# Moving p's sums, the pd parts and GpSimd's side work between the four stages of a Runge-Kutta step

## The edit

VectorE sums p's stage terms one place earlier each: the second stage input's term at the head of the third stage, the third's behind `find_own` there, the fourth's ahead of the tanh differences in the fourth stage; `add_x1` takes the place before `find_known` in the fourth stage. ScalarE makes all three p parts in the first stage; GpSimd adds the drive to all of them there, and `find_moved` is there too. The slots of the background are set anew.

```diff
-        XG_AT, HI_AT, LO_AT = [3, 6], [5, 8], [9, 13]
-        TURN_AT, ROW_SQ_AT, MEAN_AT, ROW_AT, RMS_AT = [6, 7, 8, 9], 14, 17, 18, 18
+        XG_AT, HI_AT, LO_AT = [5, 5], [6, 7], [6, 9]
+        TURN_AT, ROW_SQ_AT, MEAN_AT, ROW_AT, RMS_AT = [6, 7, 8, 9], 14, 16, 18, 18
-        QK_ADD_AT, V_ADD_AT = [22, 23, 33, 34], [46, 47]
-        HEAD_ROOT_AT, HEAD_NORM_AT = [26, 30, 38, 42], [29, 33, 41, 45]
-        HEADS_AT = [23, 23, 23, 24, 24, 25, 25, 25, 26, 26, 27, 27, 27, 28, 29, 29,
-                    34, 34, 34, 35, 35, 35, 36, 36, 37, 38, 38, 39, 39, 41, 41, 41]
-        QT_AT, KT_AT, QT_COPY_AT, KT_COPY_AT = [31, 32, 34, 35], [44, 45, 46, 47], [38, 39], [48, 49]
-        DRIVE_AT, LASTS = [12, 13, 15, 19], KT_COPY_AT[1] + 1
+        QK_ADD_AT, V_ADD_AT = [22, 22, 33, 34], [49, 50]
+        HEAD_ROOT_AT, HEAD_NORM_AT = [25, 29, 41, 45], [29, 33, 45, 49]
+        HEADS_AT = [23, 23, 23, 23, 24, 25, 25, 25, 26, 26, 26, 26, 27, 27, 27, 27,
+                    34, 34, 34, 35, 35, 35, 35, 36, 37, 37, 37, 37, 41, 41, 41, 41]
+        QT_AT, KT_AT, QT_COPY_AT, KT_COPY_AT = [31, 32, 34, 35], [46, 47, 50, 51], [38, 39], [53, 54]
+        DRIVE_AT, LASTS = [13, 15, 19, 29], KT_COPY_AT[1] + 1
...
                 if s == 0:
                     split_p(t, 1)
                     split_p(t, 2)
+                    split_p(t, 3)
                     keep_p(t)
-                if s == 1:
-                    split_p(t, 3)
...
             def stage0(t):
                 n = STAGES * t
+                background(n)
                 if t:
                     clip_q(t)
...
-                background(n)
                 tanh_change(n, 0)
...
             def stage2(t):
                 n = STAGES * t + 2
-                if t:
-                    add_x1(t - 1)
+                add_to_p(t, 1)
                 add_to(base[:, 3, :], q1[:, :], GAIN[3][0], pd_part[:, 3, :])...
                 background(n)
                 tanh_change(n, 0)
                 tanh_change(n, 1)
                 find_own(n)
-                add_to_p(t, 1)
+                add_to_p(t, 2)
                 find_known(n)
...
             def stage3(t):
...
-                add_to_p(t, 2)
+                add_to_p(t, 3)
                 background(n)
                 tanh_change(n, 0)
                 tanh_change(n, 1)
                 find_own(n)
-                add_to_p(t, 3)
+                if t:
+                    add_x1(t - 1)
                 find_known(n)
...
                 if s == 0:
                     add_drive(t, 1)
                     add_drive(t, 2)
-                if s == 1:
                     if t:
                         find_moved(t)
                     add_drive(t, 3)
```

## The program it belongs to

```python
def _derivative(q, p, drive, coupling, bias):
    i_couple = jnp.tanh(q) @ coupling.T
    dq = q - q ** 3 / 3.0 - p + drive + i_couple + bias
    dp = EPSILON * (q + ALPHA - BETA * p)
    return (dq, dp)

def _rk4_step(q, p, drive, coupling, bias):
    dq1, dp1 = _derivative(q, p, drive, coupling, bias)
    dq2, dp2 = _derivative(q + 0.5 * DT * dq1, p + 0.5 * DT * dp1, drive, coupling, bias)
    dq3, dp3 = _derivative(q + 0.5 * DT * dq2, p + 0.5 * DT * dp2, drive, coupling, bias)
    dq4, dp4 = _derivative(q + DT * dq3, p + DT * dp3, drive, coupling, bias)
    ...
    return (q_next, p_next)      # both clipped to +-20
...
x = x + trace of q over 64 steps, starting at q = p = cond
x = x + attention(rmsnorm(x) * (1 + scale(cond)) + shift(cond)),  16 heads, q and k normed per head
```

## The kernel as it stood

| | before |
|---|---|
| median of 3 runs | 491.5 us |
| the profiled execution, its own time | 490.62 us |
| span of its slowest core | 489.1 us |
| PE busy | 443.1 us (91%) |
| DVE busy | 424.5 us (87%) |
| ACT busy | 326.5 us (67%) |
| POOL busy | 302.9 us (62%) |
| chain that ended last | PE 35%, DVE 22%, POOL 16%, issue 16%, ACT 7% |

### One profiled run, no edit

The page is one execution under the profiler, slowest core; times in us unless marked ns, Lnnn a source line. Parts: engine busy times, 40 slices in busy tenths (PEclk is TensorE's granted clock), DMA queues, the critical chain, the costliest instruction groups (busy, mean ns, idle before and its releaser), DMA issues.

```text
span 489.1 us, 22590 instructions; the slowest of 8 cores (486.8 to 489.1 us)
## 1 busy us (share of the span) xinstructions
PE 443.1 (91%) x6496; PEld 338.2 (69%) x6496; DVE 424.5 (87%) x2637; ACT 326.5 (67%) x1723; POOL 302.9 (62%) x634
## 2 busy tenths in 40 slices
PE   0498999999999999999999999999999956799995
PEld 0497777777777777677777776777777745467773
DVE  2899999999999999999999999999999914799961
ACT  1457775678878877687778777868767743465641
POOL 1348874467867786776678677867885755032443
PEclk9999999555555565555555555555555569799999
DMA  7970000000020001001100200020002002514441
GB/s 168 341 272 3 3 5 3 24 4 3 4 68 3 3 19 54 3 4 47 24 2 5 68 3 5 2 68 3 4 3 68 3 20 61 158 69 149 131 152 64
DMA packets 10411, 25.60 MB, mean 52 GB/s; under 512 B 1712, under 2 KB 1712, under 8 KB 9904
## 3 DMA queue, kind: packets, MB, share of 16 engines
q1 hardware_dynamic: 9712, 23.60, 16.1%
q10 hardware_dynamic: 576, 0.56, 0.3%
HBM read 15.77 MB, written 8.39 MB: 49 GB/s over the span
## 4 chain that ended last, share of the span: by engine, by line
PE 35%; DVE 22%; POOL 16%; issue 16%; ACT 7%; DMA 2%; POOLq 1%; ACTq 0%; DVEq 0%; SPq 0%
PE psum L532 9%; PE psum L544 9%; PE psum L650 5%; DVE psum L1052 4%; POOL head_rms L1337 4%; DVE tanh_delta L1075 4%; DVE stage_out L1033 3%; POOL p_state L1314 3%; PE psum L607 3%; POOL pd_part L1309 3%; DVE known L1113 3%; PE psum L459 2%; ACT tanh_f L814 2%; DVE base L1052 2%; ACT qk_sq L750 2%
## 5 line engine op out<-in xcount | busy, mean ns | idle before, releaser
L544 PE MATMUL psum<-tanh_delta,coup_hi 128*128 128x16 f16 x4096 | 152.0, 175 | 7.6 <-DVE tanh_delta L1075 2.7
L544 PEld LDWEIGHTS psum<-tanh_delta,coup_hi 128*128 128x128 f16 x4096 | 129.8, 104 | 18.3 <-DVE tanh_delta L1075 11.7
L814 ACT ACTIVATE tanh_f<-stage_out 128x32 f32<-128x32 f32 x384 | 72.8, 227 | 67.2 <-DVE stage_out L1033 63.4
L544 PEld LDWEIGHTS psum<-tanh_moved,coup_lo 128*128 128x128 f16 x1000 | 60.2, 124 | 74.2 <-issue 63.4
L1033 DVE TENSOR_TENSOR stage_out<-psum,known 128x32 f32<-128x32 f32 x512 | 86.1, 191 | 6.8 <-PE psum L544 1.5
L1327 POOL TENSOR_TENSOR pd_part<-p_part,drive 128x64 f32<-128x64 f32 x192 | 59.3, 322 | 51.4 <-ACT p_part L800 50.8
L544 PE MATMUL psum<-tanh_moved,coup_lo 128*128 128x16 f16 x1000 | 76.0, 187 | 2.0 <-DVE stage_out L1033 1.7
L532 PE MATMUL psum<-wqkv_lo,xg_hi 128*128 128x512 f32 (+1 forms) x114 | 75.4, 691 | 0.0
L532 PE MATMUL psum<-wqkv_hi,xg_lo 128*128 128x512 f32 (+1 forms) x125 | 73.9, 640 | 0.0
L532 PE MATMUL psum<-wqkv_hi,xg_hi 128*128 128x512 f32 (+1 forms) x132 | 72.8, 617 | 0.0
L1052 DVE SCALAR_TENSOR_TENSOR psum<-stage_out,psum 128x64 f32<-128x64 f32 x320 | 65.4, 222 | 0.3 <-issue 0.2
(11 more groups left out here) (147 smaller groups left out, 918.0 us busy)
## 6 DMA issues: line engine op xcount, KB each, us to landing
v_scratch<-v_row SPq DMA_DIRECT2D x16, 256.0 KB
x_all<-v_scratch SPq DMA_DIRECT2D x8, 512.0 KB, 4.4
wqkv_f<-w_qkv SPq DMA_DIRECT2D x1, 3072.0 KB, 24.1
x_all<-x_T SPq DMA_DIRECT2D x4, 512.0 KB, 24.5
wemb_f<-w_emb SPq DMA_DIRECT2D x1, 2048.0 KB, 16.1
x_scratch<-x_row SPq DMA_DIRECT2D x8, 256.0 KB
x_in<-x_scratch SPq DMA_DIRECT2D x8, 256.0 KB, 4.8
out<-wemb_f SPq DMA_DIRECT2D x8, 256.0 KB, 4.5
```

Source lines behind the costliest of these rows:

```text
L544: mm = pe.matmul(ps_chunk(chunk), w[:, k, chunk * P:(chunk + 1) * P], x[:, k, :], start=(anew and k == 0 and chunk % 2 == 0), stop=(k == C ...
L814: act.activation(tanh_of(n)[:, half], stage_in(n)[:, half], ACT.Tanh, scale=to_q[s]).then_inc(tanh_f32_ready, 1)
```

## On the chip

Run time went down by 1.3%.

The kernel takes 484.65 us (median of six runs, 483.63 to 485.32) against 491.01 us for the kernel before (median of six runs): ratio 0.9866, 95% interval 0.9851 to 0.9881. The profiled execution took 484.0 us, its slowest core spanned 482.5 us (489.1 before).

What follows compares the result with a forecast made beforehand. It took VectorE, about 95% busy in the steps, and TensorE as nearly full, with late p lengthening steps. Removing 4.0 us of waits, less some remaining, plus a little from tanh, gave 491.5 - 4.0 = 487.5 us, range 482.5 to 492.0.

Steps and rivals of the forecast that it cites:

- VectorE's waits for the first pd part are the gain, 4.0 us.: VectorE waited 4.0 us in ten places for GpSimd's first pd part; most of that should go.
- The earlier p_raw pays only where GpSimd is free.: p_raw is made ahead of the tanh differences, some 0.6 us earlier; this pays only where GpSimd is free.
- `add_x1` costs 0.07 us in the fourth stage and gives 0.05 in the third.: VectorE's add_x1 moves from third to fourth stage: about 0.07 us lost in the fourth, 0.05 won in the third.
- The way to slower that the prediction named: ScalarE's fuller first stage delays second-stage tanh, add_x1 the fourth: 0.06 us a step, about 495 us; slower: chance 0.13.
- pd parts in the first stage free GpSimd 0.4 us earlier.: All pd parts made in the first stage free GpSimd roughly 0.4 us earlier.
- The time that GpSimd waits for p parts: Putting all pd parts into the first stage takes away part of GpSimd's 50.8 us of waiting on p parts.
- Every head power is a stage earlier, so it ends before the clip is due.: On GpSimd, every head power goes a stage earlier, so 1.67 us of power ends before p's clip is due.
- More is held back by VectorE and TensorE.: Gain beyond the forecast 487.5 us is held back by VectorE and TensorE, both nearly full.

## Review

### Why the prediction was right, and what it mis-sized

The prediction was 487.5 us, 4.0 us faster, because VectorE would no longer wait for the first pd part. The measured time is 484.65 us against 491.01, 6.4 us faster. The direction, the range and the path were right, but the gain was sized too small. The nearness of the number is in part luck: the first stages gained 8.4 us where the sum had 4.0, and the other stages lost 2.5 us which the sum did not have.

**The main cause of the measured outcome** is that GpSimd is through with the side work in its queue before the clip of p is due. Where it was not, the first pd part came late, and VectorE could not start the new step. Two of the eight steps of a tile were worst, those whose first stages are slots 12 and 0; they took 1.86 and 1.63 us before and take 1.41 and 1.37 after, together 5.0 of the 8.4 us.

- Slot 12 was cured by the new slots of the background: with these alone it took 1.44 us, the steps became 3.0 us shorter and the kernel ran at a ratio of 0.9943 (487.44 us). In the trace a head norm of 0.62 us has left the queue ahead of that clip, while a power of 1.67 us still stands in it. With that power moved off this queue instead, in the kernel before (and with it its norm, K's last transposes and copies, and V's additions, which would have been in its way), slot 12 took 1.42 us and the kernel ran at 0.9965 (0.9953 to 0.9976).
- Slot 0 was cured by making the pd parts in the first stage together with the new order, not by moving side work: the same norm and power still stand ahead of its clip, but they start earlier. With the new slots alone it stayed at 1.63 us. With the whole change but the place of the pd parts it took 1.61 us, and the steps were 2.0 us longer than in the new kernel; with the whole change but the order it took 1.48 us.

Of the 5.7 us by which the steps became shorter, the slots alone gave 3.0, pd parts in the first stage another 1.6 on top of them, and the new order of the sums the last 1.1. A queue that is too long undoes all of it: with all of the change but the slots of head work the kernel took 490.24 us (ratio 1.0003), through a queue of 4.2 us ahead of one clip in eight, which neither the kernel before nor the new one has.

Point by point:

- *VectorE's waits for the first pd part are the gain, 4.0 us.* Right as a mechanism, mis-sized. The row of waits counts only idle time between the end of one instruction and the start of the next. (The prediction set GpSimd's rows of core 4 beside VectorE's of core 0. On core 4 itself the first use of the pd part, `base0`, came at 268.07, 0.03 us behind the pd part's end, so the reading holds.) VectorE's instructions overlap: a 128x64 one lasts 0.22 us and the next one starts 0.13 us after it, so a start that is 0.09 us late shows no idle time at all. Measured from the start of the second tanh difference to that of `base0`, the 56 steps of the last seven tiles held 13.2 us before and 5.9 us after (mean of the cores); the 5.9 are 0.105 us in each step, the distance without a wait. So 7.3 us were waited, where the row shows 4.0 in ten places. This is the term that failed.
- *The earlier p_raw pays only where GpSimd is free.* Right, but that is in nearly every step: before, p_raw was there on average 0.21 us ahead of the step's last gather and the first pd part 0.91 us behind it, and `base0` was due at 0.82. The sum had no term for these steps. With the old order put back into the new kernel, the first stages got 4.1 us longer. But the second and fourth stages got 2.8 us shorter, so on the path that sets the end the order is worth about 1.1 us in the traces.
- *`add_x1` costs 0.07 us in the fourth stage and gives 0.05 in the third.* The sum left the difference out, 0.02 us a step or 1.3 us in 64. In the fourth stage `known` starts 0.19 us behind it, where it started 0.13 us behind p_raw before, as the starts in the trace show; but with the new order the fourth stages are only 0.032 us longer (1.8 us in 56), and the third stages gave nothing, 1.420 against 1.420 us. The way to slower that the prediction named, longer second and fourth stages at 0.06 us a step, was thus real and nearly of that size (0.013 + 0.034 from the kernel before to the new one), but the first stages gained more. Its reason for the second stages, ScalarE's longer first stage, carries only part: with pd parts back in their old place they were 0.010 us shorter, with the old order of the sums 0.017.
- *pd parts in the first stage free GpSimd 0.4 us earlier.* Right, and more: the last pd part is done on average 2.26 us after the gather that begins the step, and 2.87 us with them back in their old place. With them there slot 0 takes 1.61 instead of 1.37 us, and the steps are 2.0 us longer; other steps hardly notice. The time that GpSimd waits for p parts did not fall (50.8 to 49.0 us), contrary to what I wrote: it waits at another place, where the wait harms nothing.
- *Every head power is a stage earlier, so it ends before the clip is due.* The effect was right, the reason was not. At slot 12 GpSimd had worked with a pause of 0.2 us only from the last pd part to the clip, so a power earlier in the same queue frees nothing; the norm of 0.62 us that left the queue does. At slot 0 the clip still stands behind the power. Powers in third stages were harmless at three of four slots when p_raw and pd parts were early. What counts is all that stands between the last pd part and the clip: 2.8 us still fit in the new kernel (power and split), 4.2 us did not with head work back at its old slots.
- *More is held back by VectorE and TensorE.* Too cautious by 2.4 us. It now holds better: stages are 1.39 to 1.43 us on average, and TensorE has 52% of the chain instead of 35%.

The Trainium skill, page "Perfetto Trace Analysis", section "Identifying the Most-Contended Engine", advises to optimize the engine with the highest occupancy, and under "Optimization Strategy" to look for the gaps on that engine and for what blocks it. This case agrees with the second half: the gap was on VectorE (87% busy before), and what ended it was on GpSimd, the least busy of the four engines (62%), whose busy time changed by only 1.5 us.

What stays open: the order of the sums was priced on top of the other two parts, by two measurements against the kernel before made apart (ratios 0.9901 and 0.9866, whose intervals overlap slightly), and by stage lengths. With the order put into the kernel before, one product had to move, a power was pushed back and the kernel took 493.76 us, so its price alone is not known. Why the second stages lengthened by 0.017 us with it was not tried; that TensorE is then the limit is an inference from the chain.

### What to carry to other kernels

When side work is strewn over slots of a recurrence, budget it per deadline and not per slot: add up all that stands in an engine's queue ahead of the one operation that the recurrence needs, and compare it with the time to its due start. Moving one item off a queue can overload the next one (1.48 to 2.74 us here), so look at every deadline of the period after each move. And size a wait by the distance between starts, in steps with and without it, since idle time understates it where instructions overlap.

### What the runs showed of the hardware

The records of the granted TensorE clock did not go with time. Windows of the new kernel on cores 1 and 2, for the projection's products alone (PE busy and count, weight loads busy and count, granted clock, DMA):

```profile
core 1: us, PE busy (x) PEld busy (x), PEclk, DMA share, GB/s
100.00:200.00 100.00, 58.34 (x89) 25.72 (x90) 0.50 0.07 20
```

```profile
core 2: us, PE busy (x) PEld busy (x), PEclk, DMA share, GB/s
100.00:200.00 100.00, 58.53 (x90) 25.67 (x89) 1.00 0.06 20
```

At 0.50 (the 1.2 GHz level) a product takes 656 ns (58.34/89, the mean of its two widths), at 1.00 (2.4 GHz) 650 ns (58.53/90), and the two cores span 481.4 and 482.5 us. The Trainium skill, page "TensorE: Matmul & The Clock Gate", section "Seeing it yourself", warns that clock events in traces of this chip have been seen to be unreliable; these rows agree with that, since half the clock shows neither in these durations nor in the spans.

A power over 128x8 elements on GpSimd takes 1.67 us, more than four times a clip over 128x64 (0.39 us), and a dependent operation on the same engine starts 0.15 us after the end of its input behind the clip (262.88 + 0.39 to 263.42) and 0.21 us behind `head_eps` (259.79 + 0.25 to 260.25).
